# One instruction order for the first stage and the attention, with tile scaling on ScalarE and rotary sums on GpSimd

**Profile.** The page is one execution under the profiler, slowest core; times in us unless marked ns, Lnnn a source line. Parts: engine busy times, 40 slices in busy tenths (PEclk is TensorE's granted clock), DMA queues, the critical chain, the costliest instruction groups (busy, mean ns, idle before and its releaser), DMA issues.

```text
span 1518.8 us, 36150 instructions; the slowest of 8 cores (1496.5 to 1518.8 us)
## 1 busy us (share of the span) xinstructions
PE 1419.0 (93%) x11296; PEld 793.5 (52%) x11296; DVE 1198.8 (79%) x1395; ACT 1074.0 (71%) x1780; POOL 191.1 (13%) x380
## 2 busy tenths in 40 slices
PE   2778899999999999999999999969999999999997
PEld 1554444456666666656666666634444444444443
DVE  4767757779998999998989999228898888888851
ACT  1442244578898998898988898957777777777710
POOL 2210100010011111111110111002320000000011
PEclk9989887779999999999999999989999999999999
DMA  6892100322434424252120100056776556665565
GB/s 163 188 235 66 32 10 1 67 41 56 82 68 82 96 54 85 41 110 40 26 41 13 44 13 17 2 173 209 228 238 202 186 190 192 194 186 188 189 206 152
DMA packets 86020, 167.30 MB, mean 110 GB/s; under 512 B 28192, under 2 KB 34496, under 8 KB 85248
## 3 DMA queue, kind: packets, MB, share of 16 engines
q1 hardware_dynamic: 65344, 104.03, 23.3%
q0 software_dynamic: 20496, 60.96, 17.8%
HBM read 154.30 MB, written 35.65 MB: 125 GB/s over the span
## 4 chain that ended last, share of the span: by engine, by line
PE 82%; DVE 6%; DMA 5%; issue 4%; ACT 1%; POOL 1%; SPq 0%; DVEq 0%; ACTq 0%; POOLq 0%
PE ps L1085 16%; PE ps L1000 16%; PE ps L1138 13%; PE ps L1111 12%; PE ps L1048 9%; PE ps L959 3%; PE ps L1071 3%; DMA xts<-xt 3%; PE ps L1028 2%; PE ps L1019 2%; PE ps L1123 2%; PE ps L969 1%; DMA wkr_sb<-wkr 1%; PE ps L1005 1%; PE ps L948 1%
## 5 line engine op out<-in xcount | busy, mean ns | idle before, releaser
L1206 ACT ACTIVATE et<-ps 128x512 bf16<-128x512 f32 x1088 | 575.7, 610 | 89.1 <-PE ps L1048 47.5
L1379 DVE TENSOR_REDUCE mx<-ps 128x1 f32<-128x1024 f32 x448 | 524.8, 1218 | 46.9 <-PE ps L1000 37.3
L1085 PE MATMUL ps<-qh,ka 115*128 115x512 bf16 (+3 forms) x1280 | 385.9, 352 | 2.5 <-DMA qh<-kr 0.7
L1000 PE MATMUL ps<-ka,qh 112*128 112x512 bf16 (+1 forms) x1152 | 335.0, 378 | 5.0 <-issue 3.0
L1111 PE MATMUL ps<-xnTq,w1c 128*128 128x512 bf16 x1024 | 244.0, 382 | 10.7 <-DMA w1c<-w1bf 10.7
L1048 PEld LDWEIGHTS ps<-va,et 128*128 128x128 bf16 x4352 | 208.9, 98 | 82.3 <-issue 17.4
L1048 PE MATMUL ps<-va,et 128*128 128x65 bf16 x4352 | 236.0, 194 | 1.0 <-ACT et L1206 1.0
L1085 PEld LDWEIGHTS ps<-qh,ka 115*128 115x128 bf16 x1280 | 121.7, 98 | 123.3 <-issue 58.2
L1111 PEld LDWEIGHTS ps<-xnTq,w1c 128*128 128x128 bf16 x1024 | 100.7, 99 | 133.5 <-issue 14.7
L1252 ACT ACTIVATE t<-ps,b1t 128x512 f32<-128x512 f32 x128 | 86.7, 679 | 109.8 <-PE ps L1111 109.8
L1274 ACT ACTIVATE g<-t,biases 128x1024 f32<-128x1024 f32 x128 | 145.5, 1137 | 0.2
(11 more groups left out here) (111 smaller groups left out, 1464.6 us busy)
## 6 DMA issues: line engine op xcount, KB each, us to landing
w1c<-w1bf SPq DMA_DIRECT2D x128, 256.0 KB, 3.6
w2c<-w2bf SPq DMA_DIRECT2D x128, 256.0 KB, 3.2
xtile<-xb SPq DMA_DIRECT2D x32, 512.0 KB, 7.0
w1bf<-w POOLq DMA_DIRECT2D x8, 1024.0 KB, 8.6
w2bf<-w POOLq DMA_DIRECT2D x8, 1024.0 KB, 8.2
xts<-xt POOLq DMA_DIRECT2D x32, 256.0 KB, 5.1
rsd<-os POOLq DMA_DIRECT2D x32, 256.0 KB, 3.9
rl<-rsd POOLq DMA_DIRECT2D x32, 256.0 KB, 4.5
```

Of the source, the lines that this page charges most:

```text
L1000: ins = e.matmul(bank[:, m:m + wd], QH[0:112, hd % 3, oi * 128:(oi + 1) * 128], KA[0:112, hd % 4, at + m - pos:at + m - pos + wd], start=T ...
L1085: ins = e.matmul(bank[:, at:at + w], KA[0:115, h % 4, kt * 128:(kt + 1) * 128], QH[0:115, h % 3, q0:q0 + w], start=True, stop=not own)
L1206: e.activation(weights(U)[:, 0:w], bank[:, 0:w], AF.Exp, scale=SCALE96).then_inc(s_ex, 1)
L1379: e.reduce_max(MX[:, row_of(oi), at:at + 1], slot(n), axis=AX.X).then_inc(s_mx, 1)
```

**Old kernel.**

| what | value |
|---|---|
| time before, median of 3 runs | 1525.41 us (1520.44 to 1715.7) |
| profiled execution | 1520.33 us |
| its span on the slowest core, core 4 | 1518.8 us |
| spans of the 8 cores | 1496.5 to 1518.8 us |
| mean granted clock of TensorE, core 4 / other cores | 0.960 / 0.961 to 0.980 of full speed |
| busy: TensorE, VectorE, ScalarE, GpSimd | 1419.0, 1198.8, 1074.0, 191.1 us |
| row maximum of 128x1024 on VectorE, x448 | 1218 ns each |
| ScalarE GELU of 128x1024 float32, SBUF to SBUF, x128 | 1137 ns each |
| GpSimd product of 128x256, x64 | 617 ns each |

**Computes.**

```python
xn = layernorm(x)                        # x: 4 x 4096 x 1024, float32
q = [xn @ Wq, rope(xn @ Wqr)]            # 16 heads of 64 + 32
latent = xn @ Wkvd                       # 256 wide
k = [latent @ Wku, rope(xn @ Wkr)]       # the rotary 32 are shared by all heads
v = latent @ Wvu
s = q @ k.T / sqrt(96), causal           # 4096 x 4096 per head
m = max(s);  p = exp(s - m)
y = (p / (sum(p) + exp(lobo_log))) @ v @ Wo
h = fix8(pwlin_gelu(fix8(xn @ w1 + b1))) # 1024 -> 4096, rounded to multiples of 2**-8
out = x + y + fix8(h @ w2 + b2)
```

**Change tried.** There is one function that computes the orders of all engines, program_orders, for the first stage and the attention together, and the barrier between the two is gone. Everything runs through the attention's division of PSUM: transposes, latents and plain queries through the three banks of the passage, rotary products through the two slots of the ring (the rotary queries take both halves of a slot). The maxima, keys and values of head 0 can stand among the tiles of the first stage. Scores wait until all 32 square roots are done.

ScalarE scales a tile, by the reciprocal deviation and the negative product of it and the mean, which VectorE computes. VectorE multiplies rotary products out of PSUM into SBUF, and GpSimd sums them. The first stage projects only pair 0 of the plain queries; the other 28 pieces (pairs 1 to 7, four blocks each) are placed one by one in the attention, and their 3.5 MB of weights are loaded when the first stage's buffers are free. SBUF is laid out anew so that both stages fit at once; slabs, rotary weights and tables lie in the space of the later queries. The rotary key rows are copied to three other key planes by DMA instead of VectorE, and the first weight loads have a semaphore each instead of one together.

```diff
+PASSAGE = ("tr", "lat", "q", "key", "value", "query", "st")
+LOADS = ((("idn", 0), 0), (("kvd", 0), 0), (("kr", 0), 0), (("csk", 0), 0), (("ku", 0), 2),
+         (("csk", 1), 3), (("wq", 0), 3), (("cs", 0), 4), (("qr", 0), 5), (("tile", 0), 7),
...
+def program_orders(units, stream, items):
...
+        due = 40 + 11 * (28 - len(late)) < scored
+        for queue, lead in ((tiles, 0.0), (slabs, 0.02), (heads, 0.04), (rings, 0.06), (pair0, 0.3),
+                            (streams, 0.08), (ropes, -0.5 if not tiles else 0.15),
+                            (pvs, 0.1),
+                            (late, -0.5 if due else 0.8)):
+            if queue:
+                offer("pe", queue, pe_needs(queue[0]), lead)
+        if std:
+            offer("act", std, [("aggr", std[0][1])], -0.1)
+        if scale:
+            t = scale[0][1]
+            offer("act", scale, [("bias", t)] + ([("pe", ("tr", t - 5))] if t >= 5 else []), 0.0)
...
@@ score_stream
-    late = [("query", pair, b) for pair in range(1, 8) for b in LATE]
-    out = late[:12] + [("value", 0, i) for i in range(8)]
-    late = late[12:]
...
-        if late and U % 3 == 2:
-            out.append(late.pop(0))
...
@@ pool_program
+        def key_sum(s):
+            e.wait_ge(s_free, AT_FREE["kr", s])
+            e.tensor_tensor(KA[0][64:96, s * 512:(s + 1) * 512], CSK[64:96, 0, :],
+                            CSK[64:96, 1, :], ALU.add).then_inc(s_ks, 1)
+
+        def query_sum(b, g):
+            e.wait_ge(s_free, AT_FREE["rope", b, g])
+            e.tensor_tensor(QR[:, 0, g, b * 512:(b + 1) * 512], RT[:, 0, :], RT[:, 1, :],
+                            ALU.subtract)
+            e.tensor_tensor(QR[:, 1, g, b * 512:(b + 1) * 512], RT[:, 2, :], RT[:, 3, :],
+                            ALU.add).then_inc(s_qs, 1)
...
@@ pe_program
-        for n, q in enumerate(PSTEPS):
-            kind, s, part = q if len(q) == 3 else q + (0,)
-            if n >= 8:
...
-            if n == 0:
-                e.wait_ge(s_wat, 48)
...
-        e.wait_ge(s_pmm, len(PSTEPS))
-        stage_end(e, 1)
...
+        def passage_of(q):
+            n = AT_PASS[q]
+            bank = passage(n)
+            if n >= 3:
+                e.wait_ge(s_taken, AT_TAKEN[PASSED[n - 3]])
...
+        def ring_of(q):
+            n = AT_RING[q]
+            bank = slot(n)
+            if n >= 2:
+                e.wait_ge(s_free, AT_FREE[FILLED[n - 2]])
...
+        for q in ORDER["pe"]:
+            if q[0] in PASSAGE:
+                passage_of(q)
+            elif q[0] == "pv":
+                weighted(q[1])
+            else:
+                ring_of(q)
...
@@ act_program
+        def scale(t):
+            e.wait_ge(s_nb, t + 1)
+            if t >= 5:
+                e.wait_ge(s_pass, AT_PASS["tr", t - 5] + 1)
+            e.activation(xnt[:, t % 5, :], xtile[:, t % 5, :], AF.Identity,
+                         bias=mv[:, t % 5, 4:5], scale=mv[:, t % 5, 3:4]).then_inc(s_xn, 1)
...
@@ dve_program
-            e.tensor_scalar(xnt[:, t % 5, :], xtile[:, t % 5, :], mv[:, t % 5, 0:1],
-                            mv[:, t % 5, 3:4], ALU.subtract, ALU.mult).then_inc(s_ln, 1)
...
+        def negative_mean(t):
+            e.wait_ge(s_rec, t + 1)
+            e.tensor_scalar(mv[:, t % 5, 4:5], mv[:, t % 5, 0:1], mv[:, t % 5, 3:4], -1.0,
+                            ALU.mult, ALU.mult).then_inc(s_nb, 1)
```

More of the change, by code:

```diff
@@ L45, in host_tables @@
     return tiles, order, tok_q, cq, sq, csk, tri, far
[L48 to L176, removed]
@@ L199, in score_units, with front_items @@
     return out
+def front_items():
+    slabs = [q for s in range(8) for q in (("lat", s, 0), ("lat", s, 1), ("kr", s))]
+    heads = [q for b in range(4) for q in (("q", b), ("rope", b, 0))]
+    pair = [q for i in range(8) for q in (("key", 0, i), ("value", 0, i))]
+    return ([("tr", t) for t in range(32)], slabs, heads, pair, [("rope", b, 1) for b in range(4)],
+            [("query", p, b) for p in range(1, 8) for b in range(4)])
 def score_stream(units):
-    late = [("query", pair, b) for pair in range(1, 8) for b in LATE]
-    out = late[:12] + [("value", 0, i) for i in range(8)]
-    late = late[12:]
-    for U, (h, qb, tiles, last) in enumerate(units):
+    out = []
+    for U, (h, qb, tiles, _) in enumerate(units):
         if U == 0 or units[U - 1][0] != h:
@@ new lines, in program_orders @@
+def program_orders(units, stream, items):
+    begins, ends = bounds_of_maxima(items)
+    tiles, slabs, heads, pair0, ropes, late = (list(q) for q in front_items())
+    final = {h: ("st", max(i for i, u in enumerate(units) if u[0] == h)) for h in range(H)}
+    seen = {}
+    free = dict.fromkeys(("pe", "act", "dve", "pool", "sp", "dma"), 0.0)
+    order = {k: [] for k in ("pe", "act", "dve", "pool", "sp", "passage", "ring", "taken", "emptied")}
+    sp_heads = [("qh", h, b) for b in range(4) for h in range(2)]
+    sp_rows = [("m", h, half) for h in range(H) for half in range(2)]
+    sp_planes = [("plane", 1), ("plane", 2), ("plane", 3)]
+    sp_queries = [("qh", h) for h in range(2, H)]
+    sp_keys = [("kh", p, half) for p in range(1, 8) for half in range(2)]
+    sp_sums = [("y", p) for p in range(7)]
+    pool_first = [("load",) + q + (t,) for q, t in LOADS]
+    pool_after = [("second",), ("load", "late", 0, None)]
+    x_left = [("x", t) for t in range(32)]
+    stats, aggr, std, recip, bias, scale = ([(k, t) for t in range(32)] for k in
+                                            ("stats", "aggr", "std", "recip", "bias", "scale"))
+    reads, slots, copies, adds, invs = [], [], [], [], []
+    ksums, qsums, rows, norms, pvs = [], [], [], [], []
+    rings, streams = list(items), list(stream)
+    FRONT = ([("read", ("tr", t)) for t in range(32)] + [("scale", 31)]
+             + [("pe", ("lat", 7, i)) for i in range(2)] + [("ksum", 7)]
+             + [("qsum", b, g) for b in range(4) for g in range(2)])
@@ L281, in streamed @@
     def streamed(*widths):
         return sum(w / 2350 + 0.0026 for w in widths)
[L284 to L292, removed]
-        if h % 2 == 0 and h >= 2:
-            sp_plan.append(("y", h))
@@ L493, in attention_order, with keys_needed, pe_time @@
-    for _ in range(4):
-        advance_sp()
-        advance_act()
-        advance_dve()
-    return pe, act, dve, pool, t_pe
-def ring_counts(items):
-    seen, out = {}, []
-    for q in items:
-        seen[q[0]] = seen.get(q[0], 0) + 1
-        out.append(seen[q[0]])
-    return out
+    def keys_needed(q):
+        return max((at + w - 1) // 512 for _, at, w, _ in q[2]), max(oi for oi, *_ in q[2]) // 4
+    def pe_time(q):
+        if q[0] == "tr":
+            return 0.48
+        if q[0] in ("lat", "kr"):
+            return 16 * streamed(256)
+        if q[0] in ("q", "query"):
+            return 8 * streamed(512)
+        if q[0] == "rope":
+            return 16 * streamed(512)
+        if q[0] == "key":
+            return 2 * streamed(512)
+        if q[0] == "value":
+            return 8 * streamed(128)
+        if q[0] == "st":
+            return streamed(*(w for _, _, w in units[q[1]][2])) + 0.056 * sum(
+                kt % 2 == 0 and kt // 2 >= 4 * units[q[1]][1] for kt, _, _ in units[q[1]][2])
+        if q[0] == "pv":
+            return sum(w for _, _, w in units[q[1]][2]) / 128 * 0.0305
+        if q[0] == "turn":
+            return 0.15
+        return sum(streamed(w) + 0.056 * (at + w == 256 * (oi + 1)) + 0.003 for oi, at, w, _ in q[2])
@@ new lines, in pe_needs @@
+    def pe_needs(q):
+        k = q[0]
+        need = []
+        if k in PASSAGE:
+            n = len(order["passage"])
+            if n >= 3:
+                need.append(("read", order["passage"][n - 3]))
+        elif k != "pv":
+            n = len(order["ring"])
+            if n >= 2:
+                need.append(("slot", order["ring"][n - 2]))
+        if k == "tr":
+            need += [("scale", q[1]), ("load", "idn", 0)]
+        elif k in ("lat", "kr"):
+            need += [("read", ("tr", t)) for t in range(4 * q[1], 4 * q[1] + 4)]
+            need += [("load", "kvd", 0), ("load", "kr", 0)]
+        elif k in ("q", "rope"):
+            need += [("read", ("tr", t)) for t in range(8 * q[1], 8 * q[1] + 8, 2)]
+            need.append(("load", "wq", 0) if k == "q" else ("load", "qr", 0))
+        elif k == "query":
+            need.append(("load", "late", 0))
+        elif k in ("key", "value") and q[1] == 0:
+            need += [("read", ("lat", q[2], 0)), ("read", ("lat", q[2], 1)),
+                     ("load", "ku" if k == "key" else "vu", 0)]
+        elif k in ("key", "value") and q[1] >= 2:
+            h = 2 * q[1] - 3
+            need.append(("pe", final[h] if k == "key" else ("pv", final[h][1])))
+        elif k == "st":
+            h, qb, cut, _ = units[q[1]]
+            need += [("std", 31), ("load", "const", 0)]
+            if h == 0:
+                need.append(("read", ("key", 0, max(kt for kt, _, _ in cut) // 4)))
```

(216 more changed lines are left out.)

1203 lines of the change are left out of this document (561 added, 642 removed).

**Effect.** New time over old: 1.0176, so slower.

The changed kernel took 1551.42 us (median of 4 runs, 1547.69 to 1553.66) beside 1526.11 us before; the ratio is 1.0176, 95% interval 1.0135 to 1.0217. In three later jobs, each on another chip, the kernel before took 1508.75, 1514.43 and 1526.45 us. The changed kernel, timed again beside the second of these, took 1551.5 us, a ratio of 1.0247 (1.0225 to 1.0269). On the chip of the first comparison two cores of the kernel before, cores 4 and 5, had a granted clock of 0.96, the others 0.98, and ended at 1517 to 1519 us, the others at 1496 to 1506 us; so its first time is a little high. Beside the second job the change costs some 37 us. The ratios leave out executions in which the cores of a die ran longer at a lower clock, the medians keep them, and of the last experiment's four executions two were such, so that its other two times stand without a ratio.

What follows compares the result with a forecast made beforehand. The prediction took TensorE to bound the attention and sought gains ahead of it: start 20 to about 14 us, gaps and barrier 47 to about 22, so 31 us less idle time. 1525 minus 31 gave 1494 us, range 1468 to 1522.

Steps and rivals of the forecast that it cites:

- The start, 20 to 14 us of idle TensorE: Before the first transpose: a semaphore for each early load cuts TensorE's idle time from 20 to about 14 us.
- The scaling on ScalarE: First stage: a pass like 1137 ns makes some 2.2 us of ScalarE per tile, 70 us for 32, leaving new TensorE idle time.
- The gaps and the barrier: After the start, up to 270 us: head 0's work between tiles and no barrier cut TensorE idle time 47 to about 22 us.
- the 3.5 MB of weights that leave the early DMA traffic: First stage: the later query weights no longer load early; no size of its own given.
- Its matmuls are, but for their order, the same, so what can be won there is little: Attention, 270 to 940 us: TensorE busy 664.5 of 670 us, so little to win; no term in the sum.
- The feed-forward part unchanged: Feed-forward part of the kernel: its time was left unchanged in the forecast.
- The way to the other side: First stage and attention: ScalarE and three banks pace TensorE, late maxima delay attention; idle up some 25 us, 1550 us; no own chance.

Runs made afterwards that it cites:

- the last experiment: Changed kernel with maxima held back at 1.05 heads ahead, and from head 5's first scores all five engines in the previous kernel's order: 1531.15 and 1531.93 us.

**Why the prediction was wrong.**

The prediction was 1494 us with 1468 to 1522 as the range, faster; the kernel took 1551.42 us where the one before took 1526.11 us, and 1551.5 beside 1514.43 us when both were timed again (ratio 1.0247). Point by point:

- The start, 20 to 14 us of idle TensorE. Right for the first matmul: with a semaphore for each early load it came at 13.4 us instead of 20.7 (medians of the cores). But TensorE then waited 4.5 us for a scaled tile, and of the first 20 us 18.1 stayed idle.
- The scaling on ScalarE, which I feared would leave new idle time behind three banks. That cost did not come in the tile phase: all tiles were scaled at 139.7 us instead of 162.4, and with the scaling put back on VectorE the kernel took 12 us more, 1563.51 us, lost in heads 1 to 4. Priced at 1137 ns, it took 1232 ns.
- The gaps and the barrier, 47 us of idle time in the first 270 us falling to 22. This step failed: 44.8 us were left (36.7 and 8.1 us, 20 to 270 us). The 22 was not worked out from any wait. The tile phase did get shorter; the idle time came back behind it. Between 182 and 207 us TensorE's order held nothing but 17 row maxima, each waiting for VectorE: 7.9 us of streaming in 25 us, at a granted clock of 0.64. Before the change the queries of later heads, whose weights lay in SBUF, filled that place. I had counted the 3.5 MB of weights that leave the early DMA traffic as a relief only, and not as the loss of the filler. With those queries free to run there, on the weights of pair 0, which were at hand (so that the queries were not the right ones), the kernel took 1529.19 us, a ratio of 1.0126 instead of 1.0247.
- "Its matmuls are, but for their order, the same, so what can be won there is little": the attention was left out of the sum. That was the largest miss, and the step that turned the sign. What can be won there is little, but much could be lost. Between the starts of its matmuls, beyond what they have to stream, TensorE lost 68.0 us in heads 1 to 14 where it had lost 35.5 us. These 32.5 of 40.3 us are the largest part of the measured outcome, and its main cause is the new common order of the attention: other orders over the same program took back 21.2 of them (17.4 in heads 5 to 14, 3.8 in heads 1 to 4). The new order gives the row maxima precedence nearly whenever they are ready. At the ends of heads they stand up to 1.6 heads ahead (1.12 before). They stop for 8 us at each pair of heads, until its keys are there, and leave VectorE idle and ScalarE full; then VectorE is full. Heads take 48.9 and 45.9 us in turns instead of 45.2 to 45.5. With the maxima held back when the plan has them 1.05 heads ahead of the scores, the kernel took 1539.36 us, 12 us less; with the order of before from head 5 on, over the new program, heads 6 to 13 took 364.6 us, beside 375.3 changed and 362.6 before. The late queries' place in the heads did not matter: all of them as soon as their weights had come gave 1547.59 us.
- The feed-forward part unchanged: right within 2 us (10.7 and 12.7 us lost after the last head).
- The way to the other side named late maxima and 1550 us. That the time was close is luck, as the mechanism was not it: the maxima ran early, not late, and with the scaling taken off ScalarE again the last tile was scaled later, at 152.0 instead of 139.7 us.

All of 270 to 940 us had read as 664.5 of 670 us busy, which I took as a bound that an order can't break. It was the result of an order that held VectorE at 41 and ScalarE at 40 of every 45 us, evenly. With three engines at 89% or more, any unevenness costs.

With both repairs at once, paced maxima and queries free to run behind the first stage, the kernel took 1526.05 us, a ratio of 1.0083. That is 25 us back, and nearly the sum of the two by their ratios, 9 and 18 us.

What stays open: 8.0 of the 11.8 us that heads 1 to 4 lose more, of which the filler took back 2.8, and where the old order was not tried; the 3.3 us in heads 5 to 14 that the old order does not explain; and how much of what the filler gave was the clock.

**What to carry to other kernels.**

Where one engine is full and two more are near 90%, the order is part of the bound: count what the matmuls of a stretch have to stream, or their number where the mix is the same, not busy time, and look for stretches where another engine is at 100% and a third at 0. When a planner gives one queue precedence, check how far it runs ahead of its consumer, and cap that. Before moving a load later, ask what its users filled; and read the planner's own forecast per head, which here already showed 48.1 and 44.9 us.

**What was not expected of the hardware.**

- A stretch of waits costs twice. From 182 to 207 us the granted clock was 0.64, between its two levels of 1.2 and 2.4 GHz (0.5 and 1.0), after 1.00 in the 42 us before, when TensorE was busier; a 128x512 matmul beside waits is recorded at 0.63 us there and at 0.38 us elsewhere. With filler between the same maxima it was 1.00. The Trainium skill, "TensorE: Matmul & The Clock Gate", section "What's actually happening", says that the gate is set by how busy TensorE has been lately; by that rule, the trace agrees.
- The rotary sums of 128x512 take 1270 ns on GpSimd; on VectorE the same instructions took 692 ns before. The Trainium skill, "GPSIMD Engine Reference", section "Engine selection", puts two-input operations at about twice VectorE's time; the trace has 1.8 times. With the tile scaling put back on VectorE the same sums took 1441 to 1454 ns in the first 140 us. GpSimd was busy 49.5 of the 180 us from 20 to 200, and up to 300 us VectorE waited for such a sum once, for 2.8 us; no run tells what the sums cost in the whole.
